# A first-layer operand pair by DMA transpose, and another order on every engine, in a fused four-block graph network kernel

**Trace summary.** The page is one execution under the profiler, slowest core; times in us unless marked ns, Lnnn a source line. Parts: engine busy times, 40 slices in busy tenths (PEclk is TensorE's granted clock), DMA queues, the critical chain, the costliest instruction groups (busy, mean ns, idle before and its releaser), DMA issues.

```text
span 1144.7 us, 21335 instructions
## 1 busy us (share of the span) xinstructions
PE 984.3 (86%) x6252; PEld 598.9 (52%) x6252; DVE 915.4 (80%) x2390; ACT 894.1 (78%) x2001; POOL 784.6 (69%) x875
## 2 busy tenths in 40 slices
PE   3378968998998899998998899998998899999554
PEld 2334524565655565465645565464655465556344
DVE  3637497869898898989898888989899889885644
ACT  4497848887989788887989789887988788777342
POOL 3386657867688777868678777968687766855251
PEclk9679999999999999999999999999999999999767
DMA  4033224322523333332423233332514231432011
GB/s 113 19 102 84 47 56 139 83 43 52 139 47 98 62 65 121 86 80 46 143 42 95 62 71 114 83 83 46 148 37 111 48 62 60 97 75 61 19 38 37
DMA packets 204340, 86.18 MB, mean 75 GB/s; under 512 B 140624, under 2 KB 191952, under 8 KB 204240
## 3 DMA queue, kind: packets, MB, share of 16 engines
q1 hardware_dynamic: 204240, 85.10, 30.7%
HBM read 17.90 MB, written 8.39 MB: 23 GB/s over the span
## 4 chain that ended last, share of the span: by engine, by line
PE 40%; DVE 22%; POOL 15%; ACT 12%; issue 10%; DMA 0%; SPq 0%; POOLq 0%; DVEq 0%; ACTq 0%
POOL d_s L449 4%; DVE v L810 3%; PE p_a L1022 3%; DVE p_z L733 3%; PE p_n L955 3%; PE p_b L1037 3%; PE p_b L1038 3%; PE p_r L959 2%; PE p_r L955 2%; PE p_r L956 2%; PE p_n L956 2%; PE p_n L959 2%; PE p_agg L976 2%; PE p_z L959 2%; PE p_z L956 2%
## 5 line engine op out<-in xcount | busy, mean ns | idle before, releaser
L516 POOL TENSOR_TENSOR hs_st<-h_st,hs_st 128x512 f16<-128x512 f32 x128 | 148.8, 1162 | 138.1 <-ACT hs_st L606 137.9
L449 POOL TENSOR_TENSOR d_s<-h_st,c_s 128x512 f32<-128x512 f32 x128 | 163.1, 1274 | 52.1 <-ACT c_s L617 52.1
L728 DVE SCALAR_TENSOR_TENSOR p_n<-p_n,bias_hn,r_s 128x512 f32<-128x512 f32 x160 | 120.6, 754 | 78.1 <-ACT r_s L560 70.9
L601 ACT ACTIVATE p_z<-p_z,bias_rz,down 128x512 f32<-128x512 f32 x160 | 119.5, 747 | 51.4 <-PE p_z L959 50.8
L560 ACT ACTIVATE r_s<-p_r,bias_rz,down 128x512 f32<-128x512 f32 x160 | 123.7, 773 | 10.0 <-issue 5.2
L606 ACT ACTIVATE hs_st<-h_st 128x512 f16<-128x512 f32 x128 | 80.0, 625 | 65.3 <-DVE h_st L737 65.0
L553 ACT ACTIVATE res<-res,ln 128x128 f32<-128x128 f32 x256 | 105.0, 487 | 24.6 <-POOL ln L480 14.9
L955 PE MATMUL p_n<-agg_hi,v_hi 128*128 128x512 f16 x160 | 61.9, 387 | 71.7 <-DVE p_n L728 71.7
L617 ACT ACTIVATE c_s<-p_n,bi,down 128x512 f32<-128x512 f32 x160 | 123.0, 769 | 0.0
L751 DVE TENSOR_TENSOR agg_lo<-p_agg,agg_hi 128x512 f16<-128x512 f32 x160 | 109.0, 681 | 8.6 <-ACT agg_hi L564 8.6
L737 DVE TENSOR_TENSOR h_st<-p_z,c_s 128x512 f32<-128x512 f32 x160 | 110.7, 692 | 5.5
(11 more groups left out here) (208 smaller groups left out, 3038.2 us busy)
## 6 DMA issues: line engine op xcount, KB each, us to landing
x_in<-in_x_dram SPq DMA_DIRECT2D x32, 256.0 KB, 2.9
adj_in<-in_adj_dram SPq DMA_DIRECT2D x32, 256.0 KB, 3.4
adjT_mid<-adjT_pre SPq DMA_DIRECT2D x32, 256.0 KB, 2.4
x_post<-x_pre SPq DMA_DIRECT2D x32, 256.0 KB, 2.5
adjT_post<-adjT_mid SPq DMA_DIRECT2D x32, 256.0 KB, 2.8
out_dram<-v SPq DMA_DIRECT2D x32, 256.0 KB, 2.3
n_st<-hs_st SPq DMA_TRANSPOSE x128, 3.1
res<-in_L_gnn_weight_dram SPq DMA_DIRECT2D x1, 320.0 KB, 5.5
```

The costliest lines, as they stand in the source:

```text
L449: pool.tensor_tensor(d_s[:, u % 2], h_old[:, u % G], c_s[:, u % 2], ALU.subtract).then_inc(d_ready, 1)
L516: pool.tensor_tensor(hs_st[:, u % G, 1], h_st[:, u % G], hs_st[:, u % G, 0], ALU.subtract)\
L601: act.activation(p_zg[t % 2][:, :], p_zg[t % 2][:, :], ACT.Sigmoid, bias=bias_rz[:, 1:2], scale=down[:, 1:2]).then_inc(z_ready, 1)
L728: dve.scalar_tensor_tensor(out=p_n[t % 2][:, :], in0=p_n[t % 2][:, :], scalar=bias_hn[:, 0:1], in1=r_s[:, t % 2], op0=ALU.add, op1=ALU.mul ...
```

**Timings so far.**

| | before |
|---|---|
| median of three runs | 1143.09 us (1141.67 to 1143.64) |
| profiled execution: time / span | 1146.49 us / 1144.7 us |
| mean granted TensorE clock | 0.959 of full speed |
| PE, DVE, ACT, POOL busy | 984.3, 915.4, 894.1, 784.6 us (86%, 80%, 78%, 69%) |
| weight loads on PE (beside the products) | 598.9 us |
| chain that ended last | PE 40%, DVE 22%, POOL 15%, ACT 12%, issue 10% |
| DMA queues | 204340 packets, 86.18 MB, 30.9% of 16 engines' span |

**Computes.**

```python
# x, adj: (128, 128, 128); nodemask: (128, 128)
# block 0: x_tangent = artanh(|x|) * x / |x|;  s = adj @ x_tangent;  project(tanh(|s|) * s / |s|)
x = _layernorm(x + _L0_gnn_ref(x, adj))
# block 1: A = (adj != 0); five layers of a gated unit
for l in range(5):
    m = jnp.einsum('bnd,de->bne', h, weight[l])
    agg = jnp.einsum('bij,bid->bjd', A, m)
    # r, z = sigmoid(...); n = tanh(i_n + r * h_n); h = (1 - z) * n + z * h
    h = _gru_cell(agg, h, w_ih, w_hh, b_ih, b_hh)
x = _layernorm(x + h * mask)
# block 2: dinv = degree ** -0.5;  (dinv * adj * dinv) @ (x @ W.T + b)
x = _layernorm(x + _L2_gnn_ref(x, adj, W, b))
# block 3: h = layer_norm(x, gamma, beta);  x + relu((adj @ h) @ W_rel + b_rel + h @ W_root)
x = _layernorm(x + _L3_gnn_ref(x, adj, ...))
```

**Patch.** The pair `hh_first`, `hl_first` becomes one tile `hs_first`, which a DMA transpose fills from the node-major pair `n_first` (slot 18 on, one group per slot). The second copy on ACT and the subtraction on POOL that split it out of PSUM are gone; PE's fp32 transpose and the copy to `h_first` stay, and POOL now waits for that copy by name where it reads it. `PRE_NORM` moves from slot 2 to 1 and `PRE_DINV` from 13 to 12. The steps within a slot stand in another order:

| engine | before | after |
|---|---|---|
| SP | x load, turn of `hs_st`, adjT to post, adj load, adjT to mid, store, mask and x1 | adjT to post, x load, adj load, adjT to mid, turn of `n_first` (new), mask and x1, turn of `hs_st`, store |
| POOL | d, LN1_POW, NORM, LN3_POW, LN2_POW, LN4_POW, X1_LO, XT, BALL_NORM, OFF, DINV, X1T_LO, low half of `hs_st` | LN1_POW, d, NORM, LN4_POW, LN2_POW, OFF, DINV, XT, LN3_POW, X1_LO, BALL_NORM, low half of `hs_st` |
| ACT | r, agg_hi, REL, X1T, X1, X2, SQ, IN, Z, MM, z, high half of `hs_st`, CONV, X3T, candidate, BALL, X1_HI, X3, ART_LN, SUPSQ | r, agg_hi, X1T, X1, IN, MM, ART_LN, X2, SQ, REL, Z, CONV, z, high half of `hs_st`, X3T, X3, BALL, candidate, X1_HI, SUPSQ |
| DVE | LN2, r times p_n, new h, BALL_MAX, linked, agg_lo, Y, LN4, NORM_MAX, Y_BN, BALL_END, V2, ART_SERIES, V, V4, V2_BN, V_BN, LN1, LN3, DEG, DINV_MOVE, OUT, V4_BN, ART_END | r times p_n, LN2, linked, new h, BALL_MAX, agg_lo, Y, NORM_MAX, LN3, LN4, Y_BN, V2, BALL_END, V, V4, DINV_MOVE, ART_SERIES, V_BN, LN1, OUT, DEG, V2_BN, V4_BN, ART_END |
| PE | r and h part of n, aggregate, MM, X1T, V2, REL, IN, CONV, Z, z and rest of n, X3T, Y | r and h part of n, aggregate, MM, IN, X1T, V2, REL, CONV, Z, z and rest of n, Y, X3T |

```diff
-PRE_NORM = 2
+PRE_NORM = 1
...
 PRE_X1T = 18
-PRE_X1T_LO = 18
+PRE_PAIR = 18
 DINV_MOVE = 0
-PRE_DINV = 13
+PRE_DINV = 12
...
         h_first = sb("h_first", [P, G, W])
-        hh_first = sb("hh_first", [P, G, W], F16)
-        hl_first = sb("hl_first", [P, G, W], F16)
+        hs_first = sb("hs_first", [P, G, 2, W], F16)
         n_st = sb("n_st", [P, G, 2, C, P], F16)
         h_st = sb("h_st", [P, G, W])
...
+                for p, g in due(b, t, PRE_PAIR, 1):
+                    split, = counts(G * p + g + 1)
+                    ge(sp, s_set_act, SET_MASK)
+                    ge(sp, n_first_lo, split)
+                    sp.dma_start_transpose(hs_first[:, g].rearrange("p s (c d) -> p (s c) d", c=C),
+                                           n_first[:, g].rearrange("p s c d -> p (s c d)")).then_inc(first_turned[g], 16)
...
             def slot(b, t):
+                for p, g in due(b, t, PRE_LN_POW, 1):
+                    ln_pool(pool, ln1, ln1_step, LN_STEPS, p, g, ln1_pow, ln1_ready)
                 for m, u in earlier(b, t, 1):
                     h_old = h_first if u < G else h_st
                     ge(pool, cand_ready, S * m + u + 1)
+                    if u < G:
+                        ge(pool, h_first_ready, G * m + u + 1)
                     pool.tensor_tensor(d_s[:, u % 2], h_old[:, u % G], c_s[:, u % 2], ALU.subtract).then_inc(d_ready, 1)
...
-                for p, g in due(b, t, PRE_X1T_LO, 1):
-                    ge(pool, hh_first_ready, G * p + g + 1)
-                    pool.tensor_tensor(hl_first[:, g], h_first[:, g], hh_first[:, g], ALU.subtract)\
-                        .then_inc(hl_first_ready, 1)
...
+                for p, g in due(b, t, PRE_X1_LO, 1):
+                    ge(pool, n_first_hi, G * p + g + 1)
+                    pool.tensor_tensor(n_first[:, g, 1], x1_pre[:, g], n_first[:, g, 0], ALU.subtract)\
+                        .then_inc(n_first_lo, 1)
...
                 for p, g in due(b, t, PRE_X1T, 1):
                     ge(act, x1T_ps, G * p + g + 1)
                     act.activation(h_first[:, g], p_a[:, :], ACT.Copy).then_inc(h_first_ready, 1)
-                    act.activation(hh_first[:, g], p_a[:, :], ACT.Copy).then_inc(hh_first_ready, 1)
...
             def slot(b, t):
                 n = S * b + t
-                for q in due_batch(b, t, POST_LN2, -1):
-                    ln_dve(dve, st2, ln2, ln2_step, LN_STEPS, q, st2_done, x2_ready)
                 if live(b):
                     ge(dve, gates_ps, 4 * n + 2)
                     ge(dve, r_ready, n + 1)
                     dve.scalar_tensor_tensor(out=p_n[t % 2][:, :], in0=p_n[t % 2][:, :], scalar=bias_hn[:, 0:1],
                                              in1=r_s[:, t % 2], op0=ALU.add, op1=ALU.mult).then_inc(t_done, 1)
+                for q in due_batch(b, t, POST_LN2, -1):
+                    ln_dve(dve, st2, ln2, ln2_step, LN_STEPS, q, st2_done, x2_ready)
+                if t >= S - G and live(b + 1):
+
+                    g = t - (S - G)
+                    ge(dve, agg_ps, S * b + t + 1)
+                    ge(dve, adj_loaded[g], 16 * (b + 2))
+                    dve.tensor_scalar(linked[:, g], adj_in[:, g].rearrange("p c j -> p (c j)"), 0.0, None,
+                                      ALU.not_equal).then_inc(linked_ready, 1)
                 for m, u in earlier(b, t, 1):
                     ge(dve, z_ready, S * m + u + 1)
                     ge(dve, d_ready, S * m + u + 1)
...
-                if t >= S - G and live(b + 1):
-
-                    g = t - (S - G)
-                    ge(dve, agg_ps, S * b + t + 1)
-                    ge(dve, adj_loaded[g], 16 * (b + 2))
-                    dve.tensor_scalar(linked[:, g], adj_in[:, g].rearrange("p c j -> p (c j)"), 0.0, None,
-                                      ALU.not_equal).then_inc(linked_ready, 1)
...
                 g0, l, n = t % G, t // G, S * b + t
                 if live(b):
                     if l == 0:
-                        ge(pe, hl_first_ready, G * b + g0 + 1)
-                        hh, hl = hh_first[:, g0], hl_first[:, g0]
+                        ge(pe, first_turned[g0], 16 * (b + 1))
+                        hh, hl = hs_first[:, g0, 0], hs_first[:, g0, 1]
                     else:
                         ge(pe, hl_ready, SN * b + t - G + 1)
...
-                    read_by(b, "a", hh_first_ready, off_of(PRE_X1T, g, 1), g)
+                    read_by(b, "a", h_first_ready, off_of(PRE_X1T, g, 1), g)
...
```

More of the change, by code:

```diff
@@ L382, in slot @@
             def slot(b, t):
[L383 to L394, removed]
                 if t >= S - G:
@@ L401, in slot @@
                         sp.dma_start(adjT_post[:, g], adjT_mid[:, g]).then_inc(adjT_post_in[g], 16)
+                if t >= S - G - 1 and t < S - 1 and live(b + 2):
+                    g = t - (S - G - 1)
+                    at, read = counts((b + 2) * BG + C * g, G * (b + 1) + g + 1)
+                    ge(sp, v1_done, read)
+                    load_x(at, g)
                 if t >= S - G:
@@ L426, in slot @@
                         sp.dma_start(x1_post[:, g], x1_pre[:, g]).then_inc(x1_post_in[g], 16)
+                for m, u in earlier(b, t, 1):
+                    if u < SN:
+                        split, = counts(SN * m + u + 1)
+                        ge(sp, s_set_act, SET_MASK)
+                        ge(sp, hl_ready, split)
+                        sp.dma_start_transpose(n_st[:, u % G].rearrange("p s c d -> p (s c) d"),
+                                               hs_st[:, u % G].rearrange("p s w -> p (s w)")).then_inc(n_turned[u % G], 16)
+                for q, g in due(b, t, POST_OUT + 1, -1):
+                    at, rows = counts(q * BG + C * g, G * q + g + 1)
+                    ge(sp, out_ready, rows)
+                    dst = out[bass.ds(at, C), :, :].rearrange("c n d -> n c d")
+                    sp.dma_start(dst, v4[:, g]).then_inc(out_stored[g], 16)
             run(sp, slot)
@@ L455, in slot @@
                     pool.tensor_tensor(art[:, 1, part], art[:, 0, part], half16[:, 0, part], ALU.pow).then_inc(art_norm, 1)
[L456 to L465, removed]
+                for q, g in due(b, t, POST_LN4_POW, -1):
+                    ln_pool(pool, ln4, ln4_step, LN_STEPS, q, g, ln4_pow, ln4_ready)
                 for q, g in due(b, t, POST_LN2_POW, -1):
@@ L481, in slot @@
                         .then_inc(ln2_ready, 1)
[L482 to L497, removed]
                 for p, g in due(b, t, PRE_OFF, 1):
@@ L508, in slot @@
                         .then_inc(dinv_pre_done, 1)
-                for p, g in due(b, t, PRE_X1T_LO, 1):
-                    ge(pool, hh_first_ready, G * p + g + 1)
-                    pool.tensor_tensor(hl_first[:, g], h_first[:, g], hh_first[:, g], ALU.subtract)\
-                        .then_inc(hl_first_ready, 1)
+                for p, g in due(b, t, PRE_XT, 1):
+                    ge(pool, art_step, ART_STEPS * (p + 1))
+                    ge(pool, sup_ps, G * p + g - 1)
+                    pool.tensor_tensor(x_tan[:, g % 2], x_in[:, g], columns(tan_scale, g), ALU.mult)\
+                        .then_inc(x_tan_ready, 1)
+                for q, g in due(b, t, POST_LN3_POW, -1):
+                    part = slice(C * g, C * g + C)
+                    ge(pool, ln3_step, LN3_STEPS * (q + 1))
+                    pool.tensor_tensor(ln3[:, RSTD, part], ln3[:, LN3_SUM, part], half16[:, 1, part], ALU.pow)\
+                        .then_inc(ln3_pow, 1)
+                    ge(pool, ln3_pow, G * q + g + 1)
+                    pool.tensor_tensor(ln3[:, SHIFT, part], ln3[:, NEG_MEAN, part], ln3[:, RSTD, part], ALU.mult)\
+                        .then_inc(ln3_ready, 1)
+                    pool.tensor_tensor(ln3[:, LN3_BACK, part], ln3[:, LN3_RATIO, part], half16[:, 1, part], ALU.pow)\
+                        .then_inc(ln3_back, 1)
+                for p, g in due(b, t, PRE_X1_LO, 1):
+                    ge(pool, n_first_hi, G * p + g + 1)
+                    pool.tensor_tensor(n_first[:, g, 1], x1_pre[:, g], n_first[:, g, 0], ALU.subtract)\
+                        .then_inc(n_first_lo, 1)
+                for p, g in due(b, t, PRE_BALL_NORM, 1):
+                    part = slice(C * g, C * g + C)
+                    ge(pool, ball_max, G * p + g + 1)
+                    pool.tensor_tensor(ball[:, 1, part], ball[:, 0, part], half16[:, 0, part], ALU.pow)\
+                        .then_inc(ball_norm, 1)
                 for m, u in earlier(b, t, 1):
@@ L576, in slot @@
                     apply(x1_pre, v1, ln1, g, x1_ready)
+                for p, g in due(b, t, PRE_IN, 1):
+                    ge(act, adjT_ps, G * p + g + 1)
+                    ge(act, adjT_mid_in[g], 16 * p)
+                    act.activation(adjT_pre[:, g].rearrange("p c i -> p (c i)"), p_a[:, :], ACT.Copy)\
+                        .then_inc(adjT_ready, 1)
+                for p, g in due(b, t, PRE_MM, 1):
```

(77 more changed lines are left out.)

111 lines of the change are left out of this document (22 added, 89 removed).

**Predicted.** PE's idle time where two batches meet was taken to cap the removed work's gain at 22.7 us; half of it, 11 us, plus 8 us for the new orders made 19 us off 1143.1: 1124 us, range 1104 to 1147.

**Effect.** The edit saved 0.97% of the run time.

The kernel after takes 1133.22 us (median of four runs, 1130.33 to 1135.37) against 1143.37 us: the ratio is 0.9903, with a 95% interval of 0.9888 to 0.9918. The forecast was 1124 us.

What follows compares the result with a forecast made beforehand.

Steps and rivals of the forecast that it cites:

- the new orders: Small batch-wide steps behind the chain's instructions on DVE and POOL: a quarter of 4.04 us PE idle, 8 us in all.
- the removed work: POOL subtraction and ACT copy gone from 32 groups, 37.2 and 19.3 us: half of PE's capped gain, 11 us.
- the stretch where two batches meet: 43 us from 437 us, making the next batch's first-layer pair: PE has 2.84 us to give, 22.7 over eight batches.
- the stretch from 376 us: Stretch where PE idles 4.04 us, waiting for the gate chain through ACT, DVE and POOL.
- No wait for the pair: 32 DMA transposes, like those landing in 3.1 us, have about 6 us before first use: no wait expected.
- The strongest way to the other side: Later low half on POOL, pair lands late, PE waits 0.7 us in 32 slots: 22 us, 1160 us; slower 0.19.

**Why the prediction was right in its direction and half wrong in its sum.**

The kernel became faster, 1143.4 to 1133.2 us (ratio 0.9903, 0.9888 to 0.9918); the forecast was 1124 us, 19 us less. It was made of 11 us for the removed ACT copy and POOL subtraction and 8 us for the new orders. The sum was nearer than its terms, and that is luck: the first was too large and the second too small.

**Main cause.** The order of the steps, above all those of ACT and POOL together. With the order on all five engines and the old operand pair the kernel took 1131.3 us beside 1145.3 (ratio 0.9882). ACT's order alone gave 0.9985, POOL's alone 0.9994, both together 0.9911, DVE's alone 0.9948. The forecast looked for the gain of the order on DVE and POOL and did not name ACT.

**How it works.** A step is here the time from one slot's candidate activation to the next one's. ACT's new order takes two table loads of 1.28 us out of the head of the gate chain and puts them into time in which ACT was idle: the four steps around them took 26.7 us instead of 27.5 per batch. It also puts the next batch's normalised input ahead of the z gate, and that costs 0.8 us per batch as long as POOL makes the shift after its 1.27 us difference; with POOL's power first, the five steps from slot 11 to 16 fall from 37.0 to 36.0 us. This part of ACT's order pays only where POOL's fits it. DVE's order gives another 0.7 us per batch in the two steps from slot 3 to 5: seven small layer-norm instructions, 2.0 us with one held up beside POOL, no longer stand ahead of the product of the r gate. That is what the forecast had in mind for DVE. Part of the gain is in filling the pipeline: the first batch's 20 steps took 111.7 us instead of 117.1; what shortened them was not isolated.

**The term that was wrong: the removed work.** The forecast took half of PE's idle time in the stretch where two batches meet, 11 us. With 28 of 32 copies and subtractions left out and nothing in their place, the old order gained 3.8 us (ratio 0.9962, 0.9944 to 0.998). There the six steps from slot 16 to slot 2 of the next batch, in which the pair is made, fell by 0.7 us per batch, not by 1.4. In the new order the new pair gave nothing measurable: 1133.2 us (ratio 0.9903) with it, 1131.3 us (ratio 0.9882) with the old pair, and the intervals overlap. In the 43 us stretch from which the term was taken PE stayed as busy as before, 40.3 against 40.2 us. POOL had been waiting for ACT ahead of its next instructions, 137.9 us before the low half alone, so what was removed mostly became more waiting: ahead of its difference POOL waited 69.7 us for the candidate with the order alone, and 109.9 us with the pair as well. PE's free time is a cap on a gain, and half of a cap was a guess.

**The term that was too small and in the wrong place: the order.** 8 us were forecast and 13.9 measured. They were looked for where PE idled most, in the stretch from 376 us, which is about slots 9 to 13. The two steps from slot 9 kept their 12.3 us. The five from slot 11 went from 36.2 to 36.5 us, but at the same granted clock of 0.95 they fell from 36.5 to 36.1.

**"No wait for the pair".** Nearly true of the kernel after, where PE waits once, in the first batch, for 5.1 us. The new transposes landed in 4.0 us (median, 3.0 to 6.6), not in 3.1, and one of them, in batch 1, was there only 0.6 us before its use. It holds only because SP's order changed as well. In the old SP order, with the pair's transpose behind other transfers, the pair made the kernel 18.3 us slower (ratio 1.0183, 1.0146 to 1.022); with the pair's transpose issued first in its slot the same kernel took 1140.4 us (ratio 0.9952). The argument that the pair had more than a slot, some 6 us, for 3.1 us of transfer left out the queue: the fourth group's transpose stood behind one that waits for POOL's low half late in the running slot, and PE lost 2.0 us per batch ahead of this group's first product.

**The strongest way to the other side**, the pair landing late and 1160 us, was a real one: it is what the pair does in the old order, 1163.5 us. (Its own terms, 22 us on 1143.1, add up to 1165.) The cause given for it, a later low half on POOL through the new order, was not the one; it was the place in SP's queue, and PE's waits fell almost wholly on two of the four groups.

**What stays open.** DVE's order (5.7 us) and ACT's with POOL's (10.3 us) add up to 16, and all five give 13.9; PE's and SP's orders were not run alone. In the new order the kernel without 28 of the 32 transposes took 1130.3 us, and the interval of its ratio (0.9844 to 0.9896) overlaps that of the whole change; a price of the transposes is not shown. In one execution of the kernel after ACT paused for 8.3 us in all where the loop over the batches turns back (three times), against 4.5 us without the transposes and 5.2 before, and why is open.

**What to carry to other kernels.**

Before crediting removed work, look at what its engine waits for next: if that is another engine's result, most of the work becomes waiting, and a run that simply leaves it out tells its price at once. Judge an order engine by engine and then in pairs, since an early producer on one engine pays only if the engine that feeds it makes its part first; and put table loads and other fixed costs behind the head of the chain. When work moves to a DMA, look at its place among the waits of the issuing queue: here this place was worth some 23 us, while the 3 to 4 us of each transfer could be hidden. Before reading a difference between stretches of two traces, compare their granted clock.

**What the runs showed of the hardware.**

**DVE waits for POOL.** DVE's busy time fell by 22.5 us with the same instructions. Its instruction on `v` and the layer norm's columns, before and after (busy, mean ns):

```profile
L868 DVE TENSOR_SCALAR v<-v,ln 128x128 f32<-128x128 f32 x128 | 66.7, 581 | 9.9 <-POOL ln L338 9.5
```

```profile
L862 DVE TENSOR_SCALAR v<-v,ln 128x128 f32<-128x128 f32 x128 | 49.8, 451 | 7.0 <-POOL ln L337 6.6
```

The reason is seen in small instructions of the kernel before, DVE beside POOL:

```profile
516.68 0.17 DVE L836 TENSOR_SCALAR ln<-ln 128x16 f32<-128x16 f32 x1
516.88 1.16 POOL L516 TENSOR_TENSOR hs_st<-h_st,hs_st 128x512 f16<-128x512 f32 x1 [0.40 <-ACT hs_st L606]
516.88 1.18 DVE L838 TENSOR_TENSOR ln<-ln 128x16 f32<-128x16 f32 x1
517.99 1.28 POOL L449 TENSOR_TENSOR d_s<-h_st,c_s 128x512 f32<-128x512 f32 x1
518.10 1.20 DVE L840 SCALAR_TENSOR_TENSOR ln<-ln 128x16 f32<-128x16 f32 x1
519.33 0.25 DVE L843 RECIPROCAL ln<-ln 128x16 f32<-128x16 f32 x1
```

The scaling on 128x16 elements at 516.68 takes 0.17 us. The sum at 516.88 (L838), which takes 0.18 us in three other batches, takes 1.18 us, as long as POOL's 128x512 subtraction beside it; the next instruction lasts until POOL's next ends. Of the 392 DVE instructions on 128x16 tiles in the kernel before, leaving out reciprocals, 32 took over 0.6 us. All 32 ran beside a 128x512 instruction of POOL and ended within 0.05 us of its end. Of those that began beside such an instruction and stayed below 0.6 us, 15 began 0.7 us or more after its start and lasted for what was left of it (0.26 to 0.54 us), 10 began within 0.25 us of its start and stayed short, and 22 began in its last 0.2 us. None was stretched by POOL's 128x4 powers, though these take 1.01 us as well: 121 began beside one, 94 of them with two inputs, and none took over 0.23 us. The Trainium skill's "SBUF — State Buffer", section "Who interferes with whom", says that a DVE instruction with two SBUF inputs contends with a POOL instruction that reads SBUF, for a port pair that is locked exclusively. The 32 and the 15 agree; the 94 beside the small powers do not show such a hold.

With DVE's order alone the instructions of the `v` row kept their 66.7 us, with ACT's and POOL's orders together they took 49.4: which instructions meet is set by the order on the other engines. Less of this holding up is not by itself a gain: with POOL's order alone DVE was busy for 14.1 us less, 901.3 against 915.4, and the kernel took the same time (ratio 0.9994). How much of the time gained by the whole order hangs on it was not isolated.

**Table loads.** They take 1.28 us each, and the next activation starts 1.30 us after the load does. The Trainium skill's "ScalarE: Activation LUTs", section "What ACT_TABLE_LOAD costs", has 1283 ns for the load and another 1380 ns of draining per switch; the load agrees, the second part is not seen between the instructions here.

**Clock.** In 25 runs of the kernel before on one chip the mean granted TensorE clock was between 0.953 and 0.960 of full speed, and the time went with it: 1149.4 us at 0.953, 1143.5 us at 0.960. Between two single executions that can make some 6 us, over half of what this change gives. The profiled execution of after has 0.948 and took 1135.4 us; its fastest has 0.957 and took 1130.3. In the steady part of all the traces, batches 1 to 6, every fall to half speed begins in the step from slot 12 to 13, behind a stretch in which PE idles: in batch 2 of after PE was busy for 8.4 of the 10 us before 390 us, and the clock over the next 10 us was 0.66. The five steps around it take 35.7 us at full clock and 36.5 at 0.95 in the kernel before. In after all six batches have such a fall, in before four. What decides whether a batch has one was not tested.
